# Eight-head attention scores of two graphs in one set of row tiles, with new step lists, in a four-layer GNN stack

**Profile.** How to read it: one execution, slowest core, us unless ns; L and a number is a source line. 1 busy time by engine, 2 the same in 40 slices (tenths; PEclk the granted TensorE clock), 3 DMA queues, 4 the chain that set the end, 5 groups by cost and what they waited for, 6 DMA issues and landing times.

```text
span 2771.4 us, 64569 instructions
## 1 busy us (share of the span) xinstructions
PE 2601.7 (94%) x21761; PEld 2349.7 (85%) x21761; DVE 2228.9 (80%) x8352; ACT 2088.2 (75%) x5708; POOL 1289.6 (47%) x2015
## 2 busy tenths in 40 slices
PE   3799999999999999999999999999999999999985
PEld 3788888989889898888988888898988988989873
DVE  4588888878888888888888888887887878888874
ACT  3687787788788787778878777777777778778752
POOL 4444544545454454454544444444444444544431
PEclk9899999999999999999999999999999999999987
DMA  3000000000000000000000000000000000000000
GB/s 126 1 2 9 16 17 9 17 17 9 16 17 13 13 17 14 12 17 17 9 17 17 9 17 17 9 17 17 9 16 17 9 17 17 9 17 13 9 9 12
DMA packets 41288, 44.31 MB, mean 16 GB/s; under 512 B 2817, under 2 KB 40449, under 8 KB 40833
## 3 DMA queue, kind: packets, MB, share of 16 engines
q1 hardware_dynamic: 40816, 39.14, 4.4%
q10 hardware_dynamic: 144, 1.05, 0.1%
HBM read 23.40 MB, written 16.78 MB: 14 GB/s over the span
## 4 chain that ended last, share of the span: by engine, by line
PE 81%; DMA 9%; DVE 6%; issue 2%; ACT 1%; POOL 1%; SPq 0%; DVEq 0%; POOLq 0%; ACTq 0%
PE pA L1080 15%; PE pB L1187 13%; PE pB L1154 8%; PE pB L1080 6%; PE pE L1080 5%; DMA xs<-in_x 4%; PE pC L1080 4%; DMA out_x<-xs 4%; PE pF L1080 3%; PE pF L1316 3%; PE pF L1329 3%; PE pA L1306 3%; PE pE L1384 2%; PE pA L1147 2%; PE pC L1233 2%
## 5 line engine op out<-in xcount | busy, mean ns | idle before, releaser
L459 POOL TENSOR_TENSOR B_h_low<-B_e,B_h_high 128x512 fp32r<-128x512 f32 x128 | 164.9, 1288 | 351.4 <-ACT B_h_high L608 351.4
L672 ACT ACTIVATE F_s_t<-F_s_t,F_m 128x128 f32<-128x128 f32 x1024 | 318.2, 390 | 1.4 <-DVE F_m L859 1.4
L1187 PE MATMUL pB<-wout_high,B_h_high 128*128 128x258 f32 x1024 | 306.5, 299 | 6.3 <-POOL B_h_low L459 6.3
L574 ACT ACTIVATE probs<-probs,A_m 128x128 f32<-128x128 f32 x512 | 199.6, 391 | 128.8 <-DVE A_m L859 128.7
L1187 PE MATMUL pB<-wout_low,B_h_high 128*128 128x258 f32 x1024 | 291.1, 284 | 0.0
L1187 PE MATMUL pB<-wout_high,B_h_low 128*128 128x258 f32 x1024 | 290.9, 284 | 0.0
L1154 PE MATMUL pB<-probs,whs 128*128 128x128 f32 x2048 | 274.0, 277 | 3.1 <-DVE D_v_t L948 1.9
L465 POOL TENSOR_TENSOR C_hid_low<-C_hid_t,C_hid_high 128x512 fp32r<-128x512 f32 x64 | 83.0, 1297 | 416.8 <-ACT C_hid_high L541 416.8
L1154 PEld LDWEIGHTS pB<-probs,whs 128*128 128x128 f32 x2048 | 256.5, 193 | 10.2 <-issue 4.7
L1080 PE MATMUL pA<-wh_high,A_hT_high 128*128 128x512 f32 x512 | 226.4, 442 | 0.7 <-ACT whs L562 0.7
L885 DVE SCALAR_TENSOR_TENSOR B_e<-B_e,pB 128x512 f32<-128x512 f32 x256 | 171.7, 671 | 39.6 <-ACT B_e L600 39.5
(11 more groups left out here) (261 smaller groups left out, 9975.3 us busy)
## 6 DMA issues: line engine op xcount, KB each, us to landing
xs<-in_x SPq DMA_DIRECT2D x64, 256.0 KB, 2.7
out_x<-xs SPq DMA_DIRECT2D x64, 256.0 KB, 2.1
probs<-in_a_heads ACTq DMA_DIRECT2D x1, 1024.0 KB, 4.9
F_pT<-in_w_heads SPq DMA_DIRECT2D x2, 512.0 KB, 7.0
xs<-in_w_out SPq DMA_DIRECT2D x1, 1024.0 KB, 9.4
F_s_t<-in_wijT SPq DMA_DIRECT2D x1, 512.0 KB, 6.0
aout_b<-in_a_out SPq DMA_DIRECT2D x1, 256.0 KB, 10.3
D_q_t<-in_w SPq DMA_DIRECT2D x1, 256.0 KB, 6.8
```

Of the source, the lines that this page charges most:

```text
L459: pool.tensor_tensor(B_hl_t[1][:, cols], B_e[:, cols], B_hl_t[0][:, cols].bitcast(F32), ALU.subtract)\
L574: last = act.activation(A_l[:, s, h, :], A_l[:, s, h, :], ACT.Exp, scale=-1.0, bias=A_m[:, s, h:h + 1], accum_out=A_sum[:, s, h:h + 1])
L672: last = act.activation(F_s_t[:, h, :], F_s_t[:, h, :], ACT.Exp, scale=-1.0, bias=F_m[:, s, h:h + 1])
L1187: last = pe.matmul(pB[:, 0, 0:D + 2], a, w[:, k, :], start=(k == 0 and i == 0), stop=(k == KH - 1 and i == 2))
```

**Timings so far.**

- median of 3 runs: 2766.72 us (2757.14 to 2768.18)
- the profiled execution's own time: 2773.31 us
- its span: 2771.4 us
- PE busy: 2601.7 us (94%)
- PE weight loads busy: 2349.7 us (85%)
- DVE busy: 2228.9 us (80%)
- ACT busy: 2088.2 us (75%)
- POOL busy: 1289.6 us (47%)
- share of PE in the chain that ended last: 81%
- share of DMA in it: 9%
- DMA traffic over the span: 16 GB/s
- TensorE clock granted, mean: 0.978

**Reference program.**

```python
def reference(x, adj, ...):
    h = jnp.maximum(_layernorm(x), 0.0)
    x = x + L0(h)   # GAT, 4 heads of 256 (steps A), output GAT head (B, C), FFN 256-256-256, layer norm (C)
    h = jnp.maximum(_layernorm(x), 0.0)
    x = x + L1(h)   # q, k, v of 256 (D); attention with 8 heads of 32 under the adjacency mask (F); output projection
    h = jnp.maximum(_layernorm(x), 0.0)
    x = x + L2(h)   # deg * (h Wi + b) + adj @ (h Wj)  (E)
    h = jnp.maximum(_layernorm(x), 0.0)
    x = x + L3(h)   # GAT with one head of 128; output and h side by side  (E)
    return x

# the part of L1 that the change rearranges
scores = jnp.einsum('bhqd,bhkd->bhqk', q, k) * scale
scores = jnp.where(mask, -jnp.inf, scores)
attn = softmax(scores)
out = jnp.einsum('bhqk,bhkd->bhqd', attn, v)
```

**Modification.** The scores of both graphs of a pair are now made by one step `F_s`, sixteen 32-row matmuls in a row, into the whole of the four banks. The score buffer `F_s_t` has a half for each graph. Two vectors that only the setup reads are staged in buffers that later steps use (`C_h_t`, `E_aT`), a constant shrinks from 512 to 4 columns, and the splits of the later layers' weights are tied to steps C and D of the first pair instead of early steps of pairs 1 to 3. All four lists are new.

```diff
-        pickq = sb("pickq", [P, H0, P])
+        pickq = sb("pickq", [P, H0])
-        aout_b = sb("aout_b", [P, 2 * D])
-        a3_b = sb("a3_b", [P, 2 * F3])
-        F_s_t = sb("F_s_t", [P, HEADS_L1, P])
+        F_s_t = sb("F_s_t", [P, G, HEADS_L1, P])
+        aout_b = C_h_t[:, :, :].rearrange("p g d -> p (g d)")
+        a3_b = E_aT[:, :, :].rearrange("p g n -> p (g n)")
...
-            }, {("A_fleft", 0): wh_low, ("B_lowh.0", 0): wout_low, ("A_fleft", 1): other_low((W1, W2)),
-                ("A_rstd", 2): other_low((WK, WV)), ("A_fleft", 2): other_low((WQ, WO)), ("A_rstd", 3): other_low((WIJ,))})
+            }, {("A_fleft", 0): wh_low, ("B_lowh.0", 0): wout_low, ("C_hb", 0): other_low((W1, W2)),
+                ("D_rstd", 0): other_low((WK, WV, WQ)), ("D_xb", 0): other_low((WO, WIJ))})
...
             def F_max(part, c):
                 def step(g, p, s):
-                    done(dve, "F_s", g)
+                    done(dve, "F_s", p)
                     at_first(g, dve, other_lows, WIJ)
-                    before(dve, "F_pTa", g)
-                    before(dve, "F_pTb", g)
+                    before(dve, "F_pTa", g - G + 1)
+                    before(dve, "F_pTb", g - G + 1)
...
             def A_wh_hi(g, p, s):
                 if s == 1:
                     done(pe, "A_whc_hi", g - 1)
-                if p >= 4:
-                    done(pe, "F_maxa", g - 4 * G)
+                elif p >= 4:
+                    both(pe, "F_maxa", p - 4)
...
             def B_oh(g, p, s):
                 if s == 0 and p >= 3:
-                    done(pe, "F_maxa", g - 3 * G)
+                    both(pe, "F_maxa", p - 3)
...
-            def F_s(g, p, s):
-                if s == 0:
-                    done(pe, "D_kc", p)
-                    done(pe, "D_qc", p)
-                    before(pe, "F_x2", p)
-                    if p + 3 < PAIRS:
-                        both(pe, "A_attn", p + 3)
-                else:
-                    done(pe, "F_pTca", g - 1)
-                    done(pe, "F_pTcb", g - 1)
-                    if p + 4 < PAIRS:
-                        done(pe, "A_whc_hi", G * (p + 4))
-                    if p + 1 < PAIRS:
-                        done(pe, "D_low", p + 1)
-                for c in range(K):
-                    for j in range(HPC):
-                        rows = slice(j * DH, (j + 1) * DH)
-                        last = pe.matmul(F_scores[j][:, c * P:(c + 1) * P], D_q_t[rows, c, s, :], D_k_t[rows, c, s, :],
-                                         start=True, stop=True)
+            def F_s(p):
+                done(pe, "D_kc", p)
+                done(pe, "D_qc", p)
+                before(pe, "F_x2", p)
+                if p + 3 < PAIRS:
+                    both(pe, "A_attn", p + 3)
+                for s in range(G):
+                    for c in range(K):
+                        for j in range(HPC):
+                            rows = slice(j * DH, (j + 1) * DH)
+                            last = pe.matmul(F_scores[j][:, (s * K + c) * P:(s * K + c + 1) * P], D_q_t[rows, c, s, :],
+                                             D_k_t[rows, c, s, :], start=True, stop=True)
```

More of the change, by code:

```diff
@@ L24 @@
 PE_ORDER = """
[L25 to L28, removed]
+E_am:6 B_ol.1:2 C_hT:3 F_o:5 F_rT:5 D_v:4 C_hid:3 A_s.0:1 E_zT3:6 B_oh.1:2 A_wh_hi.1:1 F_out:5 A_s.1:1 E_h:6 C_ffn:3
@@ L29 @@
+B_wh0.1:2 D_q:4 B_wh1.1:2 A_pT.0:1 E_fT:6 B_wh2.1:2 A_pT.1:1 E_s:6 B_wh3.1:2 A_zT:0 F_s:4 B_ol.0:1 E_pT:6 C_fT:2 A_f:0
+E_o:6 C_s:2 B_oh.0:1 E_zT:5 A_wh_hi.0:0 A_wh_lo.0:0 C_pT:2 E_m.0:5 F_pTa.0:4 B_wh0.0:1 B_wh1.0:1 C_o:2 A_wh_lo.1:0
+F_pTb.0:4 D_zT:3 F_pTa.1:4 E_m.1:5 B_wh2.0:1 B_wh3.0:1 F_pTb.1:4 D_k:3
 """.split()
 ACT_ORDER = """
-B_highl.1:4 A_exp.0:3 E_mjhigh.1:8 F_high:7 B_negh.1:4 B_exph.1:4 A_whc_hi.1:3 A_leaky.1:3 B_highh.1:4 A_exp.1:3
-A_attn.0:3 B_whc.1:4 D_qc:6 A_high:2 A_attn.1:3 B_negl.0:3 E_hT3:8 C_leaky:4 B_expl.0:3 A_fround:2 C_exp.0:4 E_hc:8
@@ L33 @@
[L33 to L36, removed]
+A_whc_lo.0:1 B_highh.0:2 E_mjhigh.0:6 F_pTca.0:5 F_expb.1:5 F_pTcb.0:5 D_high:4 C_oexp.0:3 C_oexp.1:3 E_mjhigh.1:6
+B_whc.0:2 F_pTca.1:5 F_pTcb.1:5 D_kc:4 C_hhigh:3 A_whc_lo.1:1 B_negl.1:2 F_high:5 B_expl.1:2 C_hidc:3 A_leaky.0:1
@@ L37 @@
+E_hT3:6 B_negh.1:2 C_high:3 B_exph.1:2 A_whc_hi.1:1 B_highl.1:2 B_highh.1:2 A_leaky.1:1 A_exp.0:1 A_exp.1:1 E_hc:6
+D_qc:4 A_attn.0:1 A_attn.1:1 E_leaky:6 B_whc.1:2 A_high:0 E_exp.0:6 E_exp.1:6 E_attn:6 B_negl.0:1 F_expa.0:4 C_leaky:2
+A_fround:0 B_expl.0:1 E_high:5 B_negh.0:1 C_exp.0:2 C_exp.1:2 B_highl.0:1 B_exph.0:1 F_expb.0:4 C_attn:2 F_expa.1:4
+A_whc_hi.0:0
 """.split()
 DVE_ORDER = """
-E_stats3.1:8 C_moments.1:5 E_moments3.0:8 E_moments3.1:8 C_g.0:5 A_z.0:2 A_z.1:2 E_z3.0:8 A_recip.1:3 E_z3.1:8
@@ L40 @@
[L40 to L44, removed]
@@ L45 @@
-A_recip.0:2 E_mi.1:7 B_lowl.1:3 A_moments.1:1 E_mjlow.1:7 A_norm.0:2 F_low:6 B_hh.1:3 C_y:4 E_x3:7 A_stats.1:0
-C_stats.0:4 C_stats.1:4 A_max.1:2 C_moments.0:4 E_stats3.0:7
+F_maxb.0:5 C_max.0:3 A_frest:1 C_max.1:3 B_hl.0:2 E_low:6 C_x1.1:4 F_maxb.1:5 B_lowl.0:2 D_stats.0:4 D_moments.0:4
+D_stats.1:4 D_moments.1:4 B_hh.0:2 C_recip:3 F_suma.0:5 D_z.0:4 D_z.1:4 E_mi.0:6 E_mjlow.0:6 F_sumb.0:5 F_suma.1:5
+A_stats.0:0 A_stats.1:0 A_moments.0:0 D_low:4 F_sumb.1:5 A_moments.1:0 C_min:3 C_h.0:3 E_mjlow.1:6 F_recip:5 E_mi.1:6
@@ new lines @@
+F_rb:5 C_h.1:3 E_x3:6 E_stats3.0:6 E_stats3.1:6 E_moments3.0:6 C_hlow:3 E_moments3.1:6 F_rTc:5 F_on:5 E_z3.0:6
+E_z3.1:6 D_vc:4 B_hl.1:2 F_low:5 A_max.0:1 B_hh.1:2 B_lowl.1:2 F_x2:5 A_max.1:1 E_stats.0:5 C_y:3 A_z.0:0 A_recip.0:1
+C_stats.0:3 A_norm.0:1 A_recip.1:1 E_stats.1:5 A_norm.1:1 C_moments.0:3 A_z.1:0 E_moments.0:5 E_moments.1:5 E_fTc:6
+C_stats.1:3 C_g.0:3 E_z.0:5 C_moments.1:3 E_max.0:6 E_max.1:6 C_g.1:3 A_low:0 F_maxa.0:4 F_maxa.1:4 C_fTc:2 E_recip:6
+E_z.1:5 E_left.0:6 E_left.1:6 C_x1.0:3
@@ L47 @@
 """.split()
 POOL_ORDER = """
-E_fcopy:9 D_rstd:6 B_lowh.0:4 E_right:9 E_rstd:8 A_fleft:3 A_fright:3 C_hb:5 E_xb:8 C_low:5 D_xb:6 C_xb:3 A_rstd:2
-B_lowh.1:4 E_rstd3:8 C_rstd:5 C_fcopy:4
+A_fleft:3 A_fright:3 A_rstd:2 E_right:9 E_rstd3:8 C_hb:5 C_low:5 B_lowh.1:4 D_xb:6 E_fcopy:8 E_rstd:7 C_xb:2 C_fcopy:4
+C_rstd:5 E_xb:7 D_rstd:5 B_lowh.0:3
 """.split()
@@ L205, in gnn_stack @@
         wo_w = E_h3T[:, :].rearrange("p (k d) -> p k d", k=K)
-        wij_w = F_s_t[:, :, :].rearrange("p (k a) m -> p k (a m)", k=K)
+        wij_w = F_s_t[:, 0, :, :].rearrange("p (k a) m -> p k (a m)", k=K)
+        aout_b = C_h_t[:, :, :].rearrange("p g d -> p (g d)")
+        a3_b = E_aT[:, :, :].rearrange("p g n -> p (g n)")
         products = D_v_t
@@ L358, in _ @@
             pool.memset(pick[:, :, :], 0.0).then_inc(consts_built, 1)
-            pool.memset(pickq[:, :, :], 0.0).then_inc(consts_built, 1)
+            pool.memset(pickq[:, :], 0.0).then_inc(consts_built, 1)
             pool.memset(minus_half[:, :], -0.5).then_inc(consts_built, 1)
@@ L370, in _ @@
             built = ZEROED + 1
-            for t, rows in [(pick, part * H0) for part in range(3)] + [(pickq, q * QUAD) for q in range(P // QUAD)]:
-                pool.affine_select(out=t[:, :, :], in_=t[:, :, :], compare_op=ALU.not_equal, fill=1.0,
-                                   base=-rows, pattern=[[-1, H0], [0, P]], channel_multiplier=1)\
+            for part in range(3):
+                pool.affine_select(out=pick[:, :, :], in_=pick[:, :, :], compare_op=ALU.not_equal, fill=1.0,
+                                   base=-part * H0, pattern=[[-1, H0], [0, P]], channel_multiplier=1)\
                     .then_inc(consts_built, 1)
+                built += 1
+                pool.wait_ge(consts_built, built)
+            for q in range(P // QUAD):
+                pool.affine_select(out=pickq[:, :], in_=pickq[:, :], compare_op=ALU.not_equal, fill=1.0,
+                                   base=-q * QUAD, pattern=[[-1, H0]], channel_multiplier=1).then_inc(consts_built, 1)
                 built += 1
@@ L650, in D_kc @@
                 done(act, "D_k", p)
-                before(act, "F_s", G * p)
+                before(act, "F_s", p)
                 for c in range(K):
@@ L671, in step @@
                     for h in range(c * HPC, (c + 1) * HPC):
-                        last = act.activation(F_s_t[:, h, :], F_s_t[:, h, :], ACT.Exp, scale=-1.0, bias=F_m[:, s, h:h + 1])
+                        last = act.activation(F_s_t[:, s, h, :], F_s_t[:, s, h, :], ACT.Exp, scale=-1.0, bias=F_m[:, s, h:h + 1])
                     last.then_inc(S["F_exp" + part], 1)
@@ L718, in _ @@
                 "E_attn": copy("E_pT", "E_attn", E_aT[:, :, :].rearrange("p g n -> p (g n)"), pE[:, W:2 * W]),
-            }, {("A_leaky.0", 0): wout_high, ("B_negl.0", 0): wout_dots_high, ("A_leaky.0", 1): other_high((W1, W2)),
-                ("A_leaky.1", 1): other_high((WK, WV)), ("A_leaky.0", 2): other_high((WQ, WO)),
-                ("A_leaky.1", 2): other_high((WIJ,))})
```

(30 more changed lines are left out.)

**Outcome.** The kernel now needs 2.8% less time.

The changed kernel takes 2683.46 us (median of 4 runs, 2681.77 to 2685.39) against 2761.93 us for the kernel before in the same comparison (2753.94 to 2768.18). The ratio is 0.9718, with a 95% interval of 0.9687 to 0.9749: 2.8% faster. The profiled execution spans 2681.8 us.

What follows compares the result with a forecast made beforehand. The prediction took TensorE to bound most rounds, with occasional stops from waits on x's slots. From 2767 us it subtracted 64 (slots), 3 (score tiles) and 10 (fill and drain), giving 2690 us, range 2650 to 2740.

Steps and rivals of the forecast that it cites:

- the main cause: At x's eight slots, DVE waits on store and load, sometimes stopping TensorE; the new lists remove this, about 64 us.
- The step on its size: Slot wait sized from four pairs taking 163.20 us instead of 159.2: 1.0 us per pair, about 64 us over 64 pairs.
- The set of score tiles: On TensorE, a single set of score tiles removes one tile-shape entry and exit per pair, 3 us together.
- Fill and drain: At the kernel's start and end, one round less of pipeline depth shortens both, taken as 10 us.
- The other side: Score banks held for both graphs stall TensorE's head products, 1.7 us in each pair, ending near 2800 us; slower 0.06.

**Why the prediction was right.**

The forecast was 2690 us with a range of 2650 to 2740; measured were 2683.46 us, a ratio of 0.9718 (0.9687 to 0.9749). The direction, the size and the main cause held. The terms behind the sum did not all hold, and two of them missed in opposite directions.

**The main cause: no more waiting for a slot of x.** The kernel before has eight slots for pairs of graphs. A slot's store and next load took 6.5 us from the last write on DVE to the first statistics of its next user, and only four short steps stood between the two in DVE's list, so DVE idled 1.3 to 3.9 us on the load in every round (46 of 46 between 400 and 2300 us, 2.28 us in the mean) and TensorE then stood behind DVE. The forecast said that the new lists take this wait away. They do: 51 us now lie between the two (GpSimd, not DVE, now writes last to the slot, and even so the load lands 29.6 us ahead of its use), and DMA went from 9% of the chain that ended last to 0%. Three runs show that this is the cause. A ninth slot in the kernel before, with lists and scores untouched, gave 2678.25 us, and its mean round fell from 41.25 to 39.51 us. A ninth slot in the changed kernel gave nothing (2682.19 us). The changed kernel with its stores held back, so that again only four short steps were left between the release of a slot and the statistics, took 2807.56 us, with DVE idle on the load for 2.95 us per round.

**The step on its size failed.** The forecast took 1.0 us per round, 64 us in all, as the difference between one four-round stretch (163.2 us) and four rounds of 39.79 us. Its premise was that only now and then a round is hit. Both numbers were off, since every round waited: the mean round over 48 rounds was 41.25 us, and the round without any such wait is 39.51 us. The wait was worth 1.74 us per round, 84 us over the 48 rounds in the middle.

**What made the sum come out nevertheless** is a cost that the sum left out: the new lists. Their round is 39.96 us, 0.45 us longer than that of the old lists with nine slots, although the merged scores save 0.21 us in it. By this count about 0.66 us per round goes to the new order and to what it still has to wait for behind the merged scores. How it divides is not shown. TensorE waits 0.29 us per round for GpSimd's split of layer 4's logits, but that wait hides others: with it removed by one moved step on ACT the round fell by 0.02 us only (2681.88 us), since TensorE then waited 0.27 us more elsewhere, and with that one made shorter too the kernel took 2679.84 us and a third had come up. DVE, busy for 35.5 of 40 us, has no slack behind the scores: moving half of them one product later cost 1.19 us per round (2754.77 us). In total the rounds gave 62 us over the 48 in the middle, where the sum had 64 for the wait over all 64 pairs. That these agree is luck: a gain taken too small and a cost left out nearly cancelled.

**The set of score tiles** was taken for 3 us in all. TensorE's time at the scores fell from 1.32 to 1.10 us per pair, which is 0.21 us unrounded and 13 us over 64 pairs. A kernel with the scores cut in two again, and DVE served no later, lost the 0.21 us again (and took 2730.97 us, the rest being waits).

**Fill and drain** were taken for 10 us, from one round less of depth. Up to pair 4 the changed kernel was 14.4 us earlier, and from pair 56 on 9.4 us shorter. The reason given was wrong for the fill. With the weight splits put back at their old places and the new lists kept, pair 4 started at 204.6 us, later than the 194.3 of the kernel before, and the kernel took 2706.06 us. With the new setup alone, in the old lists, it started at 181.5 us, which is 12.8 of the 14.4 us. So it is the setup, and the later weight splits in it, that shortens the fill. The drain does go with the lists: behind the output product of the last pair 151 to 155 us were left in every kernel with the old lists, whatever its slots and scores, and 142 to 145 us in every one with the new lists. Whether it is their depth or their order no run separates.

**The other side** was that score banks held for both graphs make TensorE wait, 1.7 us per pair. With the merged scores in the old lists and nine slots the round was 40.50 us instead of 39.51. With the 0.21 us saved this is a loss of about 1.2 us per pair, and the same kernel with eight slots took 2805.27 us, slower than the kernel before. The size was near, the mechanism mostly another: 0.48 us of the loss is TensorE's wait for ACT's exponentials of layer 4, 0.26 us one for DVE ahead of layer 1's output product, and only 0.32 us stand at the head products. With the merged scores the new lists reach 39.96 us where the old ones need 40.50 us, so they keep this cost smaller, but they don't earn it back.

**Where it leaves the change:** the kernel before with a ninth slot and the new setup, and no new scores or lists, took 2664.83 us (0.9631, 0.9612 to 0.9650). It is faster than the change by 18.6 us, so the merged scores and new lists together cost time once the slots suffice. What stays open is how much the new setup is worth with eight slots: alone it gave 0.9984 (0.9966 to 1.0001).

**What to carry to other kernels.**

When a ring of buffers connects stages of a software pipeline, count the steps between the last use of a slot and the first use of its next load on the engine that does both. If they are shorter than store and load together, try one more slot before anything else. Look for the last writer on every engine, since a new order can move the last write to another one. To size such a wait take the mean over many rounds and not one good round, since a round that looks undisturbed can still hold some of it. Tie setup work to the first step that needs it, and price a new order of work separately from the wait that it was made to remove.

**What the runs showed of the hardware that was not expected.**

DVE is busier by 76 us in the changed kernel with the same instructions. One of them is the cause of most of it: normalising one graph's x ahead of layers 3 and 4 (`TENSOR_SCALAR`, 128x256, SBUF to SBUF). Its 256 instances took 187.1 us together, against 119.5 us before. The shortest is 0.38 us, but 93 of 190 between 400 and 2300 us of the changed kernel took over 0.8 us, and none did there in the kernel before; over a round that is 1.49 against 0.34 us above the shortest. Each of the 93 ran beside one of two GpSimd operations that read and write SBUF, as here:

```profile
527.40 1.28 POOL L477 TENSOR_TENSOR xs<-xs,beta_b 128x512 f32<-128x512 f32 x1
527.47 1.36 DVE L828 TENSOR_SCALAR E_z_t<-xs,E_mv,E_rs 128x256 f32<-128x256 f32 x1
```

DVE starts 0.07 us after GpSimd and ends 0.15 us after it. The Trainium skill, SBUF — State Buffer, section SBUF: two separate sides, says that DVE in a two-port mode and GpSimd take a shared pair of ports as an exclusive lock, for a whole instruction. The trace agrees in that the short operation lasts as long as the long one beside it (1.36 against 1.28 us). No run here moved the one away from the other, so what this overlap costs the changed kernel was not measured.

The kernel before is also less steady: its runs over all comparisons lay between 2749.87 and 2775.30 us, those of the changed kernel between 2681.77 and 2685.39. The spread may belong to the wait for the slots, but this isn't shown: with twelve runs each, the new setup alone, which still waits, spread over 17.7 us and the changed kernel with its second score step one product later, which does not, over 3.9 us, while the changed kernel with its stores held back waits too and spread over 5.4 us in four.
